# Mixing the collection of heavy edge groups with the first light groups in a two-layer graph network on Trainium2

## The diff under test

Six heavy groups are collected alone. The other 21 are walked one by one, and behind 15 of them (every third of the first nine, then each of the last twelve) stands one light group, on all three compute engines. A heavy product from the seventh group on uses one PSUM bank, `psum_sup`, in place of four, so each waits until the one before it has been added. Light messages go to accumulator 0 at first; accumulators 1, 2 and 3 join from messages 2, 8 and 20. The later support blocks and the steps of the heavy nodes' first-layer sums start 15 light groups later, and the limit that guards their order is moved with them. The reduction of the count table moves from behind light group 0 to behind light group 16.

```diff
+ALONE = 6
+MIXED = 15
+FIRST = (2, 8, 20)
...
         def acc_of(k):
-            return k % ACCS
+            known = 1 + sum(k >= first for first in FIRST)
+            return k % known
...
+        def lights_behind(h):
+
+            return 1 if h >= HEAVY - 12 or h >= ALONE and (h - ALONE) % 3 == 2 else 0
+
+        def light_behind(h):
+
+            return sum(lights_behind(i) for i in range(h)) if lights_behind(h) else None
...
+        def bank_of_hit(k):
+
+            return banks[k % GROUP] if k < ALONE * GROUP else psum_sup
 
         def sup_after(g):
 
-            s = EARLY + g // EVERY
-            return s if g % EVERY == 0 and s < BLOCKS else None
+            s = EARLY + (g - MIXED) // EVERY
+            return s if g >= MIXED and (g - MIXED) % EVERY == 0 and s < BLOCKS else None
...
@@ ScalarE
-                for h in range(HEAVY):
-                    weigh(h)
-                win_low(0)
-                win_low(1)
-                mix_out(0)
-                for g in range(LIGHT):
+                def light(g):
                     if g + 1 < LIGHT:
                         mix_out(g + 1)
                     for c in range(GROUP):
...
+                for h in range(HEAVY):
+                    weigh(h)
+                    if h == ALONE - 1:
+                        win_low(0)
+                        win_low(1)
+                        mix_out(0)
+                    if lights_behind(h):
+                        light(light_behind(h))
+                for g in range(MIXED, LIGHT):
+                    light(g)
@@ VectorE
-                for h in range(HEAVY):
-                    hits(h)
-                    if h:
-                        collect(h - 1)
-                collect(HEAVY - 1)
-                for g in range(LIGHT):
+                def light(g):
                     match(g)
                     win_high(g)
-                    if g == 0:
+
+                hits(0)
+                for h in range(HEAVY):
+                    if h + 1 < HEAVY:
+                        hits(h + 1)
+                    collect(h)
+                    if h == ALONE - 1:
+                        light(0)
+                    if lights_behind(h):
+                        light(light_behind(h) + 1)
+                for g in range(MIXED + 1, LIGHT):
+                    light(g)
+                    if g == MIXED + 1:
                         nc.vector.tensor_reduce(count_sum, counts.rearrange("p h n -> p n h"), AX.X, ALU.add).then_inc(count_summed, 1)
@@ TensorE
                 pe.wait_ge(hit_weighted, k + 1)
-                if h:
+                if k >= ALONE * GROUP:
+                    pe.wait_ge(hit_added, k)
+                elif h:
                     pe.wait_ge(hit_added, k - GROUP + 1)
...
-                for h in range(HEAVY):
-                    for c in range(GROUP):
-                        hit(h, c)
-                pe.wait_ge(hit_added, HC)
-                spread(0)
-                mix_group(0)
-                spread(1)
-                for G in range(LIGHT):
+                def light(G):
                     if G + 1 < LIGHT:
                         mix_group(G + 1)
                     pe.wait_ge(mix_ready, G + 1)
...
+                for h in range(HEAVY):
+                    for c in range(GROUP):
+                        hit(h, c)
+                    if h == ALONE - 1:
+                        spread(0)
+                        mix_group(0)
+                        spread(1)
+                        pe.wait_ge(hit_added, ALONE * GROUP)
+                    if lights_behind(h):
+                        light(light_behind(h))
+                pe.wait_ge(hit_added, HC)
+                for G in range(MIXED, LIGHT):
+                    light(G)
```

## The computation

```python
# x: (6250, 512); 100000 edges (src, dst), sorted by dst; edge_weight: (100000,)
# dst = 6250 * u**2, so the first nodes receive very many edges
support = x @ L0_weight
out = segment_sum(edge_weight[:, None] * support[dst], src, 6250) + L0_bias
x = layernorm(x + out)
agg = segment_sum(x[src], dst, 6250)
deg = segment_sum(ones, dst, 6250)
h = agg / maximum(deg, 1)[:, None]
x = layernorm(x + relu(x @ W_self.T + h @ W_neigh.T + b))
```

## Where the time went without the edit

| what | value |
|---|---|
| median of 3 runs | 2764.44 us (2762.54 to 2770.14) |
| profiled execution | 2760.58 us, span 2758.8 us |
| PE / DVE / ACT / POOL busy | 85% / 56% / 35% / 65% of the span |
| software DMA queue q0 | 151424 packets, 354.51 MB, 68.0% of 16 engines |

### Profiler output for the unedited kernel

How to read it: one execution, slowest core, us unless ns; L and a number is a source line. 1 busy time by engine, 2 the same in 40 slices (tenths; PEclk the granted TensorE clock), 3 DMA queues, 4 the chain that set the end, 5 groups by cost and what they waited for, 6 DMA issues and landing times. The chain is left out here.

```text
span 2758.8 us, 31881 instructions
## 1 busy us (share of the span) xinstructions
PE 2340.2 (85%) x8168; PEld 1136.1 (41%) x8168; DVE 1541.7 (56%) x4578; ACT 966.1 (35%) x1748; POOL 1780.3 (65%) x1362
## 2 busy tenths in 40 slices
PE   6658898899898888877776599878999999999997
PEld 2224444444444444443342244333444444444443
DVE  7676555554555555555553688432455555666664
ACT  1224555554555544444444244300111111222221
POOL 1006888888887888888888300165677777777772
PEclk9999999999999999999998799998999999999999
DMA  9948999999999999999999999776777777777773
GB/s 343 400 156 131 169 164 168 165 169 161 166 164 162 164 146 140 141 148 136 141 140 136 325 397 403 277 259 225 239 233 223 225 225 227 229 235 235 231 232 104
DMA packets 265883, 574.85 MB, mean 208 GB/s; under 512 B 31629, under 2 KB 31866, under 8 KB 265566
## 3 DMA queue, kind: packets, MB, share of 16 engines
q0 software_dynamic: 151424, 354.51, 68.0%
q1 hardware_dynamic: 78222, 151.08, 15.2%
q10 hardware_dynamic: 36048, 67.12, 6.8%
HBM read 301.20 MB, written 284.23 MB: 212 GB/s over the span
## 5 line engine op out<-in xcount | busy, mean ns | idle before, releaser
L553 POOL DMA_INDIRECT acc<-room x676 | 1071.8, 1586 | 438.6 <-ACT room L699 233.7
L597 POOL DMA_INDIRECT room<-z_dram,idx_all x676 | 675.3, 999 | 487.8 <-issue 423.8
L1208 PE MATMUL bank<-room 128*128 128x512 f32 x1352 | 699.2, 641 | 7.4 <-ACT room L699 7.3
L1305 PE MATMUL bank<-room,sel 128*128 128x512 f32 x1352 | 626.9, 609 | 35.2 <-ACT room L793 24.8
L699 ACT ACTIVATE room<-bank 128x512 f32<-128x512 f32 x676 | 396.9, 595 | 546.4 <-DMA acc<-room 521.0
L985 DVE SCALAR_TENSOR_TENSOR room<-agg,in_hi,room 128x512 f32<-128x512 f32 x169 | 127.2, 752 | 589.9 <-ACT room L654 588.0
L1305 PEld LDWEIGHTS bank<-room,sel 128*128 128x128 f32 x1352 | 255.9, 195 | 337.3 <-issue 299.9
L793 ACT CAST room<-sel 128x512 bf16<-128x512 f32 x169 | 104.3, 617 | 779.3 <-DVE sel L1074 776.7
L1200 PE MATMUL bank<-room 128*128 128x128 f32 x1352 | 201.6, 296 | 195.5 <-issue 180.8
L1208 PEld LDWEIGHTS bank<-room 128*128 128x128 f32 x1352 | 245.8, 204 | 196.4 <-issue 146.3
L1200 PEld LDWEIGHTS bank<-room 128*128 128x128 f32 x1352 | 180.7, 203 | 301.5 <-issue 301.2
(11 more groups left out here) (150 smaller groups left out, 2141.7 us busy)
## 6 DMA issues: line engine op xcount, KB each, us to landing
room<-acc SPq DMA_DIRECT2D x196, 256.0 KB, 5.5
acc<-agg SPq DMA_DIRECT2D x3, 12800.0 KB, 74.8
acc<-in_x ACTq DMA_DIRECT2D x1, 12544.0 KB, 66.0
first_dram<-agg ACTq DMA_DIRECT2D x49, 256.0 KB, 4.7
room<-first_dram SPq DMA_DIRECT2D x49, 256.0 KB, 6.6
x_dram<-room ACTq DMA_DIRECT2D x49, 256.0 KB, 5.4
z_dram<-room ACTq DMA_DIRECT2D x49, 256.0 KB, 5.6
room<-z_dram SPq DMA_DIRECT2D x49, 256.0 KB, 4.1
```

What stands on the lines that cost most here:

```text
L553: nc.gpsimd.indirect_dma_start(acc_tensors[acc_of(k)], bass.IndirectOffsetOnAxis(to_all[:, HC + k:HC + k + 1].bitcast(U32), axis=0), msg[: ...
L597: nc.gpsimd.indirect_dma_start(gathered[:, slot, :], None, z_dram, bass.IndirectOffsetOnAxis(idx_all[:, k:k + 1].bitcast(U32), axis=0),).t ...
L1208: nc.tensor.matmul(psum_msg[c][:], mix[:, q, c * P:(c + 1) * P], win[:, q, :], start=True, stop=True).then_inc(msg_summed, 1)
L1305: nc.tensor.matmul(psum_sum[q][:], sel[:, q, c, :], gathered[:, slots + c, :], start=c == 0, stop=c == GROUP - 1)
```

## Measured

New time over old: 1.046, so slower.

The changed kernel took 2892.64 us (median of 4 runs, 2891.79 to 2895.47) against 2764.93 us before (median of 4 runs). The ratio is 1.046, 95% interval 1.044 to 1.048: it is slower by 127.7 us, where 2808 us was forecast. The profiled execution's span is 2893.7 us.

A forecast was written before the change was run, and what follows sets the result against it. Bound: light groups' indirect DMAs, so light group 16's start. 84 + 6 x 7.2 + 15 x 15.9 = 366 us, then count reduction (10.6 us) and match: about 382 against 337, 45 us lost; 2808 us, range 2782 to 2832.

The forecast's parts named there:

- the 44 us that the forecast had: Whole kernel: light group 16's messages put at about 382 us against 337, 45 us lost, so 2808 us.
- Light group 16 as the measure: Light messages: what counts is when light group 16 begins at 7.5 us a group; 382 us against 337.
- The mixing would not be free: Mixed part: engines wait in turn, so the up to 120 us of 16 light groups is not won; 45 us lost.
- a chain of match, mixing product, messages, evictions, window, weighing, next heavy product: Around a light group: match 2.15, mixing product to last eviction 5.6, window 0.7, weighing 0.45, hand-overs 0.4; 9.3 us.
- a pair: Mixed part, heavy group with a light one behind it: 9.3 us chain and four chunks, 15.9 us, 15 times.
- a heavy group alone: Heavy group without a light one: four chunks plus 0.6 us of one-hot comparisons, about 7.2 us, six times.
- Its two starts: Light group 16's messages: 217.3 + 16 x 7.5 = 337 us before, about 382 us after the change.
- The strongest other side: Mixed part: weighing and evictions hide behind other work, pair about 12.3 us, 2755 us; chance 0.10 faster by over 0.3%.
- product 0.90 us: Heavy chunk with one bank: the TensorE product's term, 0.90 us of the chunk's 1.66 us.
- The chunk: Heavy products with one bank: addition 0.57, hand-over 0.14, product 0.90, about 0.05 back, so 1.66 us.

## Review

### Why the direction was right and the size wrong

**Main cause.** The change makes every heavy product from the seventh group on wait for the addition before it, in one bank. TensorE then idles in every chunk (one heavy product and its addition). Its granted clock falls, to 0.67 between 200 and 340 us against 0.94 there before, and the product that stands in the chain goes from 0.90 to 1.64 us. With small filler products in TensorE's waits, which held the clock at 1.00 in that stretch, and with the order and the bank as they were, the kernel took 2812.2 instead of 2892.6 us: 80.4 of the 127.7 us lost went with the clock. The other 47 us are close to the 44 us that the forecast had, for product and addition in turn and for the engines that wait for each other around a light group.

**Light group 16 as the measure: right.** The forecast took the loss as the delay of light group 16, behind which the messages keep their pace of 7.5 us a group. The delay was 129.4 us (340.7 to 470.2), the span grew by 134.9 us, and the pace behind it was the same 32 messages in 60 us.

**The mixing would not be free: right.** The forecast followed a chain of match, mixing product, messages, evictions, window, weighing, next heavy product. The trace shows this turn. With the clock held by fillers, a pair (a heavy group with a light one behind it) measured 15.7 us where 15.9 was forecast, a heavy group alone 7.35 where 7.2 was, and light group 16 started 45.6 us later than before where 45 was forecast. Its two starts, 337 us before and 382 us after, were each forecast about 4 us too early (340.7 and 386.3 us), and that the two misses cancel is luck. The strongest other side, a pair of 12.3 us with weighing and evictions hidden and a faster kernel, did not occur. With four banks and fillers together a pair took 13.1 to 14.4 us from 182 us on, 17.0 to 18.7 us before that, and the kernel 2789.4 us, 1% above the kernel before. In the changed kernel itself the stretch from 158 to 194 us, in which the DMA queues had been idle, is used at a share of 0.36 only.

**The step that failed: "product 0.90 us".** The chunk was forecast as 0.57 + 0.14 + 0.90 + 0.05 = 1.66 us and measured 2.51: 0.57 + 0.15 + 1.64 + 0.16. The 0.90 came from rows at full clock, where other products overlapped the additions. It was carried into a chain in which TensorE stands idle for the rest of the chunk, so the sum put the fall of the clock at nothing. The same mistake sat in the light part, where eight mixing products took 2.04 us for 1.05. By the measured durations a group without a light one is 10.1 us, not 7.2, and a pair 20.5, not 15.9: 6 x 2.9 + 15 x 4.6 = 86 us more than forecast, and the kernel came out 85 us above the forecast. Of the 4.6 us in a pair, 2.6 lie in its four chunks, of which three ran slow, and 2.0 in the turn around the light group. The row that should have warned stood in the timeline before. TensorE had been idle for 13.00 us, most of it during VectorE's 10.6 us reduction, and the eight mixing products that followed took 2.05 us, against 1.14 us for a later eight:
```profile
212.04 2.05 PE L1200 MATMUL bank<-room 128*128 128x128 f32 x8 [13.00 <-DVE room L962]
...
227.32 1.14 PE L1200 MATMUL bank<-room 128*128 128x128 f32 x8
```

**How the clock fell.** In the changed kernel the first products in the single bank, those starting from 87.17 to 92.47 us, still took 0.90 us, some 1.77 us apart. Then they grew longer:
```profile
92.47 0.90 PE L1198 MATMUL bank<-agg 128*128 128x392 f32 x2 [0.89 <-DVE agg L973]
94.45 0.95 PE L1198 MATMUL bank<-agg 128*128 128x392 f32 x2 [1.08 <-DVE agg L973]
96.26 1.65 PE L1198 MATMUL bank<-agg 128*128 128x392 f32 x2 [0.86 <-DVE agg L973]
```
With the single bank kept and no light group mixed in, the products fell the same way (0.90 us at 91.49 us, 1.65 us at 95.56 us), the clock stayed at 0.50 from 120 to 280 us, and the kernel took 2853.9 us, 90.8 above the kernel before. So mixing is not needed for the fall. The Trainium skill, TensorE: Matmul & The Clock Gate, section What's actually happening, says that the throttled state is the default and activity releases it. The runs agree: in the mixed kernel the clock between 200 and 340 us was 0.67 with the gaps left open and 1.00 with the same gaps filled.

**Why the parts do not add up.** Four banks in place of the one gave back 79 us, the filled gaps 80, both together 103 (101 by the ratios to the kernel before on the same chip). In large part they mend one loss from two ends: the bank makes the gap, the gap costs the clock. Letting ScalarE weigh ahead of the light group gave 60.8 us where the wait itself was worth an estimated 31; there the clock rose to 0.84 and many of the products took 0.90 us again.

**What was not separated.** With four banks and fillers 27 us are left. How they divide between the turns around the light groups, the clock that was not fully held before 200 us (0.87 to 0.91), the gradual opening of the accumulators and the fillers' own time was not tried. Light group 16 started only 19.7 us late in that run, so part of the 27 us arises behind it, from a cause that stays open.

### What to carry to other kernels

When a change turns overlapped products into a chain with gaps, do not take their duration from the overlapped rows: look for the same product behind an idle stretch in the trace, and work out the sum at that clock too. Giving up PSUM banks to let two stages share TensorE can cost more than the sharing wins: here the single bank by itself cost 90.8 us, since every chunk then held one more wait. Before interleaving two loops, write down which engine each hand-over waits for.

### What the runs showed of the hardware that was not expected

- The clock fell although the gaps were short. In the kernel with the single bank and no mixing, the products that started from 86.18 to 91.49 us took 0.90 us, with gaps of 0.86 to 1.07 us behind them; from 95.56 us on they took 1.65 us, and the clock read 0.50 from 120 to 280 us.
- Added work made the kernel faster by 80.4 us: 9 small products of 0.67 us together in each gap, and the clock stayed at 1.00.
- Moving four 128x196 weighings ahead of a light group, a wait of about 2 us, brought many of the products of 1.64 us back to 0.90 (clock 0.84 for 0.67 between 200 and 340 us) and gave 60.8 us.
- The spacing of VectorE's additions with four banks depends on the stretch: 1.2 to 1.6 us in the kernel before while large DMAs filled the queues (111.51, 113.03 and 114.59 us), 0.83 us after they had ended (190.02, 190.86 and 191.69 us). Each addition reads its column from SBUF into a register; whether that read is what the DMAs slow was not tested.
